# One PSUM bank for every small matmul, a third bank for the second score pass, and the sequence gate worked inside layer 1

## The chip, the cores and the metric

The kernel runs on one NeuronCore of a Trainium2 chip. The metric is the device time of one execution in microseconds (us). Every time below is of that one core.

## The reference, cut to what matters

```
x: 8 batches x 512 tokens x 128     mod = (silu(c) @ wmod) -> sa, ca, ga, sb, cb, gb
h = ln(x) * (1 + ca) + sa
x = x + ga * outer_attention(h)     # 16 heads of 8, scores from (h Wqk) . h, softmax over all 512
h = ln(x) * (1 + cb) + sb
y = h
for l in (0, 1):                    # a two-layer transformer on y
    y = y + causal_attention(ln1(y))          # 16 heads of 8
    g = ln2(y)
    l = 0: y = y + sum over the 2 best of 8 experts, chosen per TOKEN
    l = 1: y = y + sum over the 2 best of 8 experts, chosen per SEQUENCE from mean(g, tokens) @ gate_w
           expert(g) = gelu(g @ w1 + b1) @ w2 + b2     # 128 -> 512 -> 128
out = x + gb * y
```

## The kernel before, in words

Everything stays on one core, and each engine has its own hand-written queue; semaphores hold the queues together. There are three attention phases of eight batches each (the outer one, layer 0, layer 1), then the sequence experts. An attention phase runs one **body** per batch, of 16 steps `k`. In a step TensorE writes four *first* scores of the batch (L1737, head by head, so that VectorE can take the row maxima, L1360 under the causal mask or L1363 in the outer phase), and four *second* scores of an earlier step (L1752; the maxima are folded in, so ScalarE's exponentials, L1015, come straight out of PSUM). First scores run 8 steps (`LAG`) ahead of second ones; two steps (causal) or one (outer) after those come the weighted sums of the values (`weigh`, L1767). GpSimd masks the causal blocks between (L801). `sel` is 2 in the causal phases and 1 in the outer one. The tail of a batch falls into the body of the next.

PSUM has eight banks. First scores use banks 0 to 2, second scores banks 3 and 4 (`bank_k`, L387), weighted sums bank 5 (AV). Banks 6 and 7 (MA, MB) are for the small work on TensorE: transposes of the row maxima (`max_T`, L1664), of the normalised tokens and heads (`normed_T`, `heads_T`, both L1625), the projections (`project_q` L1678, `project_k` L1684, `project_v` L1691, `project_out` L1720), the selection of heads and denominators (`select_heads`, L1700) and the gates. A second score waits until the exponential of the score two places before it has emptied the bank:

```
wait(pe, s["exp_done"], b * UNITS + max(0, u + 1 - (5 - first_banks(ph))))
```

A small matmul calls `take("A")` or `take("B")` (L1631), which makes TensorE wait until the last user of that bank has been copied out. The copies are ScalarE's (hT L987, q and k L994, L996 and L1006, v L1026, yT L1032) or VectorE's (`copy_shift` L1383, head normalisation L1388 and L1392, residual add L1401).

In layer 0 the token gate of batch `i-2` is worked inside body `i`: GpSimd normalises (L705, L709), TensorE transposes (`route_T`), ScalarE scales (`route_affine`, L969), TensorE makes logits (`route_logits`, L1644), VectorE picks (ten pieces, `GATE_PIECES`), and TensorE counts the tokens ahead (`route_rank`, L1651 and L1654), for which GpSimd first adds up earlier counts (`route_before`, L717 and L720). In layer 1 a body only takes raw statistics of its finished batch (L1335). The **sequence gate** comes after the last residual add, for all eight batches in a row: aggregate (L1531), reciprocal deviations on GpSimd (L937, L939), normalise (L1537), transpose (L1625), scale and sum over the tokens (ScalarE L1136, into `hT_all`), logits (L1923), choice (L1541 to L1564, with one power on GpSimd, L941), spread over the partitions (L1925). Then SyncE reads the choice and loads each expert's weights (`fill_slots`, L601), and TensorE runs 16 experts (L1859, L1866).

SyncE's queue carries the split projections through DRAM into `stacks` and the shifted rows of maxima (L468, L476, L501).

Of the kernel before, what the change touches and what calls it, by code (L numbers as in the profile page):

```python
# [13 lines left out]
P = 128  # L14
EPS = 1e-5
# [20 lines left out]
def adaln_block(nc, x_in, params, Wv, bv, Wo, bo, ln1_w, ln1_b, ln2_w, ln2_b, wq, wk, wv, wo, bq, bk, bv2, bo2,  # L36
# [33 lines left out]
    with ExitStack() as ctx:  # L70
# [158 lines left out]
        seq_xn = [xn, y_sb]  # L229
        stats_all = sb("stats_all", [P, NB * TC, 6])  # L230
        mv_all = sb("mv_all", [P, NB * TC, 2])
        ve_all = sb("ve_all", [P, NB * TC])
        rstd_all = sb("rstd_all", [P, NB * TC])
# [19 lines left out]

        routed = nc.dram_tensor("routed_rows_dram", [ROWS, P], F32, kind="Internal").ap()
# [4 lines left out]
        MA, MB = banks[6], banks[7]  # L259
        HB = banks[0:4]  # L260
# [58 lines left out]
        for n in ("stats_done", "mv_chain", "xn_ready", "xT_ready", "hT_ready"):  # L319
# [10 lines left out]
            "mv_chain", "aggregated", "rstd_chain", "rstd_ready", "gate_chain",  # L330
# [10 lines left out]
        SLOT_DMAS = 4  # L341

# [44 lines left out]
        def bank_k(ph, u):  # L387
            return banks[first_banks(ph) + u % (5 - first_banks(ph))]
# [34 lines left out]
        def _(sp):  # L423
# [78 lines left out]

            def attention(ph):
# [13 lines left out]
                def run(follow=None):  # L517
# [7 lines left out]
                    def body(i, q, prev, cur, nxt):  # L525
# [4 lines left out]
                        next_ready("spill_q", i, q, cur, nxt)  # L530
                        if cur:
                            shift_rows(ph, i, q, 1)
# [3 lines left out]
                        if cur:  # L536
                            shift_rows(ph, i, q, 2)
                    batches(sp, ph, body)
# [47 lines left out]
            sp.wait_ge(seq["picked"], 1)  # L586

            def fill_slots(j):
                for slot in range(NSLOT):
# [4 lines left out]
                    sp.wait_ge(seq["picked"], 1)  # L594
# [9 lines left out]
            with sp.Fori(1, NB // 2) as j:  # L604
                fill_slots(j)


        @block.gpsimd
        def _(pool):
# [89 lines left out]
            def route_normalise(b, piece):  # L699

                t = route_xn[b % 2]
                if piece == 0:
                    wait(pool, x_rows_out[b % 2], b // 2 * (16 * 2 * TC) + (0 if b % 2 else FILLED) if b > 1 else 0)
                    wait(pool, tok["xT_ready"], R0 + b - 1 if b > 1 else 0)
                    pool.tensor_tensor(t, tokens(yr, b), mean_var2[:, :, 0:1].to_broadcast([P, TC, P]), ALU.subtract)\  # L705
# [21 lines left out]
            def route_scatter(b, n):  # L727

                c, m = n // 2, n % 2
                if n == 0:  # L730
# [6 lines left out]
                    .then_inc(x_rows_out[b % 2], 16)  # L737

# [4 lines left out]
            def attention(ph):  # L743
# [70 lines left out]
                def run(follow=None):  # L814
# [14 lines left out]
                    def body(i, q, prev, cur, nxt):  # L829

                        for k in range(STEPS):
# [25 lines left out]
                            if routed_at(ph, i, 1) and k == 15:  # L857
                                route_rstd(i - 1)
# [75 lines left out]
            wait(pool, layer[1].s["residual_done"], 2 * NB)  # L934

            wait(pool, seq["aggregated"], NB * TC)
# [1032 lines left out]
```

## Time and profile before

| | us |
|---|---|
| three runs | 1740.97, 1744.89, 1728.86 (median 1740.97) |
| the profiled execution | 1729.16, its span 1727.6 |
| TensorE busy: matmuls, weight loads | 1424.1 (82%), 727.2 (42%) |
| VectorE busy | 1155.5 (67%) |
| ScalarE busy | 948.2 (55%) |
| GpSimd busy | 731.1 (42%) |

The mean granted TensorE clock is 0.933 of full speed. Shares are of the whole span, which has stages with different limits; a body is read from its own window. PE stands for TensorE's matmuls, PEld for its weight loads, DVE for VectorE, ACT for ScalarE, POOL for GpSimd, SPq for SyncE's queue. Matmul ends are modelled, so consecutive matmuls overlap in the rows.

### The profile page before, as it was taken

What the parts mean: (1) busy time and instruction counts of PE and PEld (TensorE: products, weight loads), DVE (VectorE), ACT (ScalarE), POOL (GpSimd) and SP (SyncE); (2) the same over time, 40 slices, a digit from 0 to 9 for tenths busy, and PEclk for the clock granted to TensorE, in tenths of its full rate; (3) what the DMA queues carried; (4) which work ended last, traced back from release to release, by engine and by line L of the source; (5) the groups of instructions that cost most, each with busy time, mean ns of one, the idle gap of its engine ahead of it and who ended that gap; (6) DMA issues with size and microseconds to landing.
All of it is one profiled execution on the core that took longest, in us unless ns stands there. A gap on an engine that the chain in (4) does not pass through costs nothing. (4 is left out here: it accounts for less than half of the span.)

```text
span 1727.6 us, 34739 instructions
## 1 busy us (share of the span) xinstructions
PE 1424.1 (82%) x9799; PEld 727.2 (42%) x9799; DVE 1155.5 (67%) x3992; ACT 948.2 (55%) x2082; POOL 731.1 (42%) x880
## 2 busy tenths in 40 slices
PE   5688888888867998999995599915889999994996
PEld 2123333233223444444443588802344444442675
DVE  4688888998918889988882111107988998863343
ACT  2177677777744666665653355502656666662442
POOL 5213223232424457776656311066666655421122
PEclk9999999999988999998997799956999999996998
DMA  3643433334313332233300344324333333300331
GB/s 79 173 113 105 124 75 90 102 105 123 74 50 75 75 74 53 65 74 82 84 15 31 101 135 134 115 62 95 79 73 73 88 83 75 76 2 17 107 102 44
DMA packets 92496, 142.52 MB, mean 82 GB/s; under 512 B 15351, under 2 KB 79054, under 8 KB 87438
## 3 DMA queue, kind: packets, MB, share of 16 engines
q1 hardware_dynamic: 84046, 102.04, 25.6%
q0 software_dynamic: 8272, 38.42, 6.7%
q8 instruction: 74, 1.21, 0.3%
q14 instruction: 104, 0.85, 0.2%
HBM read 90.44 MB, written 66.85 MB: 91 GB/s over the span
## 5 line engine op out<-in xcount | busy, mean ns | idle before, releaser
L1015 ACT ACTIVATE work<-bank 128x512 f32<-128x512 f32 (+3 forms) x1536 | 677.5, 492 | 417.6 <-PE bank L1752 408.2
L1737 PE MATMUL bank<-stacks 48*128 48x512 bf16 (+4 forms) x1536 | 476.4, 342 | 81.2 <-DVE row_max L1360 34.8
L1360 DVE CUSTOM_DVE_ANT_0 bank<-bank,mask_q 128x512 f32<-128x512 f32 (+3 forms) x1024 | 480.0, 509 | 90.4 <-PE bank L1737 71.6
L1752 PE MATMUL bank<-stacks 50*128 50x512 bf16 (+4 forms) x1536 | 468.1, 337 | 68.9 <-ACT work L1015 50.2
L1363 DVE TENSOR_REDUCE row_max<-bank 128x1 f32<-128x512 f32 x512 | 324.0, 681 | 59.3 <-PE bank L1737 57.9
L1767 PE MATMUL bank<-work,Vt 128*32 128x512 f32 (+3 forms) x3072 | 334.8, 508 | 12.0 <-ACT av_sb L1021 7.6
L1752 PEld LDWEIGHTS bank<-stacks 128*128 128x128 bf16 (+1 forms) x1536 | 140.0, 100 | 422.4 <-ACT work L1015 323.8
L801 POOL TENSOR_SCALAR_AFFINE_SELECT work<-work 128x512 f32<-128x512 f32 x256 | 162.5, 635 | 300.4 <-ACT work L1015 299.4
L1737 PEld LDWEIGHTS bank<-stacks 112*128 112x128 bf16 (+1 forms) x1536 | 139.4, 98 | 176.1 <-DVE row_max L1360 80.2
L1360 DVE DVE_READ_ACCUMULATOR2_ANT row_max<- 128x1 f32 x1024 | 141.8, 138 | 0.1
L1513 DVE TENSOR_TENSOR work<-bank,qk_f 128x256 f32<-128x256 f32 x39 | 16.6, 425 | 151.0 <-PE bank L1889 151.0
L1767 PEld LDWEIGHTS bank<-work,Vt 128*32 128x32 f32 x3072 | 62.7, 109 | 113.1 <-issue 88.4
L1700 PEld LDWEIGHTS bank<-head_sel,av_sb 128*128 128x128 f32 x768 | 98.1, 199 | 15.5 <-issue 14.5
L1700 PE MATMUL bank<-head_sel,av_sb 128*128 128x36 f32 x768 | 101.0, 279 | 1.6 <-ACT av_sb L1021 1.6
L1124 ACT ACTIVATE work<-bank,cols 128x256 f32<-128x256 f32 x156 | 66.0, 472 | 65.3 <-PE bank L1904 65.3
L656 POOL TENSOR_SCALAR var_eps<-mean_var 128x4 f32<-128x4 f32 x32 | 7.4, 232 | 211.5 <-DVE mean_var L1183 210.4
L670 POOL TENSOR_TENSOR qk_f<-qk_f,q_parts 128x512 f32<-128x512 f32 x24 | 27.7, 1155 | 123.7 <-ACT q_parts L1004 105.9
L1889 PE MATMUL bank<-w_sb,work 128*128 x624 | 76.6, 276 | 3.5 <-ACT work L1124 3.5
L1146 ACT ACTIVATE work<-bank,w_sb 128x512 f32<-128x512 f32 x64 | 43.9, 687 | 61.4 <-PE bank L1859 61.1
L1904 PE MATMUL bank<-work 128*128 128x256 f32 x312 | 75.4, 386 | 1.8 <-ACT work L1114 1.8
L1889 PEld LDWEIGHTS bank<-w_sb,work 128*128 128x128 f32 x624 | 72.7, 192 | 5.1 <-issue 5.1
L688 POOL DMA_INDIRECT w_sb<-routed_rows_dram,place_now x64 | 62.4, 974 | 29.4 <-DMA routed_rows_dram<-work 16.1
(228 smaller groups left out, 1737.4 us busy)
## 6 DMA issues: line engine op xcount, KB each, us to landing
stacks<-q_parts_dram SPq DMA_DIRECT2D x48, 384.0 KB, 5.4
stacks<-k_parts_dram SPq DMA_DIRECT2D x48, 384.0 KB, 5.4
work<-in_L_ffn_e_w_dram POOLq DMA_DIRECT2D x39, 256.0 KB, 2.9
q_parts_dram<-q_parts SPq DMA_DIRECT2D x48, 192.0 KB, 2.7
w_sb<-in_L_ffn_e_w_dram SPq DMA_DIRECT2D x32, 256.0 KB, 2.9
q_parts_dram<-q_parts SPq DMA_DIRECT2D x48, 128.0 KB, 2.6
stacks<-shift SPq DMA_DIRECT2D x384, 2.0 KB
k_parts_dram<-k_parts SPq DMA_DIRECT2D x32, 192.0 KB
```

The source lines that it names most:

```text
L688: pool.indirect_dma_start(out=fetched[par][:, m, :], out_offset=None, in_=routed[:, :], in_offset=bass.IndirectOffsetOnAxis(ap=place_now[p ...
L801: pool.affine_select(out=block_, in_=block_, compare_op=ALU.is_ge, fill=0.0, base=0, pattern=[[0, HG], [1, P]], channel_multiplier=-1).the ...
L1015: act.activation(probs(ph, step)[:, second_head(ph, n), :], bank_k(ph, u)[:, 0:w], ACT.Exp, scale=SCALE).then_inc(s["exp_done"], 1)
L1124: act.activation(blk_hid[j % 2][:, f, :], HB[f][:, 0:BLK], ACT.Gelu, bias=cols[:, bass.ds(e * FC + (B1 + f), 1)]).then_inc(tok["gelu_done" ...
L1360: dve.tensor_tensor_reduce(bank_q(ph, v)[:, 0:w], bank_q(ph, v)[:, 0:w], mask_q[:, S - w:S], 1.0, NEG, ALU.add, ALU.max, row_max[:, at:at ...
L1363: dve.tensor_reduce(row_max[:, at:at + 1], bank_q(ph, v)[:, 0:w], AX_X, ALU.max)\
L1700: ins = pe.matmul(MB[:, c * 36:(c + 1) * 36], av_sb[g % 2][:, c * P:(c + 1) * P], head_sel[:, :], start=True, stop=True)
L1737: pe.matmul(bank_q(ph, v)[:, 0:w], queries[rows_, h // 2, c * P:(c + 1) * P], Ks[q][rows_, h // 2, 0:w], start=True, stop=True).then_inc(s ...
L1752: pe.matmul(bank_k(ph, u)[:, 0:S - lo], Ks[q][rows_, h // 2, c * P:(c + 1) * P], queries[rows_, h // 2, lo:S], start=True, stop=True).then ...
L1767: ins = pe.matmul(AV[32 * n:32 * n + 32, lo:S], Vt[q][:, c, g * HG + n, :], probs(ph, step)[:, n, :], start=(c == 0), stop=(c == TC - 1))
L1889: ins = pe.matmul(YB[j % 2][:, s_ * P:(s_ + 1) * P], blk_hid[j % 2][:, f, s_ * P:(s_ + 1) * P], w2_sb[:, bass.ds(e, 1), f, :].rearrange("p ...
L1904: pe.matmul(HB[f][:, 0:BLK], blk_w1[j % WSLOT][:, f * P:(f + 1) * P], blk_hT[j % 2], start=True, stop=True).then_inc(tok["hidden"], 1)
```

## The change

**Banks.** All small work goes through bank 7, now called MX, and `take()` waits for the last user of that one bank. Bank 6 becomes a third bank for second scores, which then wait for the exponential three places before.

**Order in a body.** Small matmuls and their copies are spread so that a step has few users of MX: the q copies of the causal phases move up to step 2 and those of k down to step 5, `project_v` to step `LAG + sel + 3`; of the token gate `route_T`, scaling and logits move to steps 3, 4 and 5 (from 5, 6, 7), the choice to steps 6 and 7 (from 8 and 9), and `route_before` with its power to step 7 (from 9), while `route_rank` stays at 9.

**Sequence gate.** In layer 1 a body takes statistics and their aggregate of its finished batch, GpSimd makes the deviation at step 15 and normalises at steps 0 and 1 of the next body, TensorE transposes at step 3 and ScalarE scales and sums at step 4. As `hT_all` shares memory with the attention, the first six results wait in two slots, are written to DRAM by SyncE and are read back in the last two bodies. The gate of the first seven batches (`HEAD`) is worked in the last body (steps 7 to 15). The eighth batch is finished inside the first group of experts, which then belongs to batches 0 and 1.

```
-            return banks[first_banks(ph) + u % (5 - first_banks(ph))]
+            return SCORE_K[u % len(SCORE_K)]
...
-                    wait(pe, s["exp_done"], b * UNITS + max(0, u + 1 - (5 - first_banks(ph))))
+                    wait(pe, s["exp_done"], b * UNITS + max(0, u + 1 - len(SCORE_K)))
...
-            def take(bank):
-                wait(pe, *freed[bank])
+            def take():
+                wait(pe, *freed["M"])
...
                 def project_q(b):
-                    take("A")
+                    take()
                     pe.wait_ge(s["hT_ready"], b + 1)
-                    pe.matmul(MA[:, :], ph.wq, hT[:, :], start=True, stop=True).then_inc(s["q_proj"], 1)
-                    freed["A"] = (s["q_copied"], b + 1)
+                    pe.matmul(MX[:, :], ph.wq, hT[:, :], start=True, stop=True).then_inc(s["q_proj"], 1)
+                    freed["M"] = (s["q_copied"], b + 1)
...
+                            if ph is layer[1] and i >= NB + 2 and k == 3:
+                                take()
+                                route_T(i - 2)
+                                freed["M"] = (tok["hT_ready"], R0 + i - 1)
+                            if ph is layer[1] and i == 2 * NB and k == 7:
+                                take()
+                                sequence_logits(0)
+                                freed["M"] = (seq["gate_chain"], 1)
+                            if ph is layer[1] and i == 2 * NB and k == 14:
+                                take()
+                                sequence_spread(0)
+                                freed["M"] = (seq["gate_chain"], 8)
...
-                                if k == 9:
+                                if k == 7:
                                     route_before(i - 2)
                                     route_gap(i - 2)
...
+                            if ph is layer[1] and i >= NB + 2 and k < 2:
+                                route_normalise(i - 2, k)
+                            if ph is layer[1] and i == 2 * NB and k == 9:
+                                sequence_gap(0)
-                            if routed_at(ph, i, 1) and k == 15:
+                            if ph is not outer and i >= ph.first_batch + 1 and k == 15:
                                 route_rstd(i - 1)
...
+            def spill_hidden(b):
+                sp.wait_ge(tok["hT_ready"], Q0 + b + 1)
+                sp.dma_start(hT_dram[b], w1_sb[:, 4 + b % 2, :]).then_inc(seq["hT_spilled"], 16)
+            def load_hidden(batches_):
+                sp.wait_ge(layer[1].s["scores_k"], (2 * NB - 1) * UNITS)
+                for b in range(*batches_):
+                    sp.wait_ge(seq["hT_spilled"], (NB - 2) * 16)
+                    sp.dma_start(hT_all[:, b * S:(b + 1) * S], hT_dram[b]).then_inc(seq["hT_loaded"], 16)
...
-                            if k == LAG + sel + 3 and prev and ph is layer[1]:
-                                sequence_stats(i - 1)
+                            if k == LAG + sel + 3 and prev and ph is not outer:
+                                route_stats(i - 1)
+                            if ph is layer[1] and i == 2 * NB and k in SEQ_GATE:
+                                sequence_gate(0, SEQ_GATE.index(k))
...
-            dve.wait_ge(layer[1].s["residual_done"], 2 * NB)
-            dve.wait_ge(seq["mv_chain"], NB * TC)
-            for n in range(NB * TC):
-                dve.bn_aggr(mv_all[:, n, :], stats_all[:, n, :]).then_inc(seq["aggregated"], 1)
-            dve.wait_ge(seq["rstd_ready"], 1)
...
```

TensorE's queue from the end of the last attention body to the first expert, before. `head_sel` is head selection, `y_sb` under `ident` the transpose of the heads, `wo_sb` the output projection; `xn` and `y_sb` in the eight rows after it hold normalised batches of the sequence gate.

```order
L1700 MATMUL bank<-head_sel,av_sb 128x36 x4
L1625 MATMUL bank<-ident,y_sb 128x128 x4
L1720 MATMUL bank<-wo_sb,yT 128x128 x4
L1625 MATMUL bank<-ident,xn 128x128 x4
...
L1625 MATMUL bank<-ident,y_sb 128x128 x4
L1923 MATMUL bank<-gate_sb,hsum 8x8
L1925 MATMUL bank<-seq_both,ones_all 128x32
L1859 MATMUL bank<-stacks,w_sb 128x512 x8
```

The gate stands whole behind the output projection. TensorE's queue at the same place after the change:

```order
L1692 MATMUL bank<-gate_sb,hsum 7x8
L1813 MATMUL bank<-work,Vt 32x256 x4
L1813 MATMUL bank<-work,Vt 32x128 x4
L1746 MATMUL bank<-head_sel,av_sb 128x36 x4
L1655 MATMUL bank<-ident,y_sb 128x128 x4
L1766 MATMUL bank<-wo_sb,yT 128x128 x4
L1700 MATMUL bank<-seq_both,ones_all 128x14 x2
L1917 MATMUL bank<-stacks,w_sb 128x512 x8
L1655 MATMUL bank<-ident,w_sb 128x128 x4
L1924 MATMUL bank<-w_sb,work 128x128 x16
```

Between the output projection and the first expert eight transposes and the logits have gone; one spread of seven batches is left, and the transpose of the eighth batch stands behind the first experts' matmuls.

GpSimd's queue from late in one layer-1 body to early in the next, before. L660 and L663 normalise a coming batch, L688 fetches rows of layer 0's experts, L801 masks.

```order
L660 TENSOR_TENSOR xn<-yr,mean_var 128x512
L801 AFFINE_SELECT work<-work 128x4x128
L688 DMA w_sb<-routed_rows_dram,place_now 128x128
L663 TENSOR_TENSOR xn<-xn,rstd 128x512
L801 AFFINE_SELECT work<-work 128x512
L688 DMA w_sb<-routed_rows_dram,place_now 128x128
L801 AFFINE_SELECT work<-work 128x4x128
L688 DMA w_sb<-routed_rows_dram,place_now 128x128
```

Here two whole-tile operations (L660, L663) share the queue with fetches and masks. GpSimd's queue at the same place after the change:

```order
L680 TENSOR_TENSOR xn<-xn,rstd 128x512
L827 AFFINE_SELECT work<-work 128x512
L705 DMA w_sb<-routed_rows_dram,place_now 128x128
L712 TENSOR_SCALAR var_eps<-mean_var 128x4
L714 TENSOR_TENSOR rstd<-var_eps,minus_half 128x4
L827 AFFINE_SELECT work<-work 128x4x128
L705 DMA w_sb<-routed_rows_dram,place_now 128x128
L725 TENSOR_TENSOR w_sb<-yr,mean_var 128x512
L827 AFFINE_SELECT work<-work 128x4x128
L705 DMA w_sb<-routed_rows_dram,place_now 128x128
L729 TENSOR_TENSOR w_sb<-w_sb,rstd 128x512
```

Four instructions (L712, L714, L725, L729) have come in among the fetches and masks.

## Rows read from the trace of the kernel before

**Rows 1.** Windows: us, busy us of each engine (count), granted clock, DMA share, GB/s.

```profile
305.03:410.00 104.97, 90.97 (x662) 31.45 (x660) 94.65 (x202) 77.61 (x146) 31.51 (x34) 1.00 0.39 102
...
648.40:697.13 48.73, 43.98 (x350) 21.91 (x349) 43.62 (x193) 30.94 (x76) 35.81 (x45) 1.00 0.29 69
...
747.03:799.66 52.63, 48.08 (x350) 24.32 (x349) 43.72 (x194) 31.20 (x76) 35.60 (x46) 0.90 0.34 75
...
1357.56:1402.60 45.04, 42.39 (x334) 20.24 (x333) 41.90 (x171) 29.98 (x75) 29.99 (x36) 1.00 0.37 84
...
1567.91:1598.10 30.19, 8.88 (x36) 6.05 (x37) 13.31 (x82) 6.83 (x16) 6.31 (x3) 0.56 0.11 24
```

**Rows 2.** Waits in two outer bodies, 305.03 to 410: total us, times, longest.

```profile
PEld bank L1752 <- ACT work L1015: 38.5, 58, 1.0
...
PE bank L1752 <- ACT work L1015: 9.9, 18, 1.0
...
DVE row_max L1363 <- PE bank L1737: 7.1, 18, 0.7
```

**Rows 3.** Waits in two layer-0 bodies, 648.40 to 747.03.

```profile
PEld bank L1752 <- ACT work L1015: 18.0, 37, 0.8
...
DVE bank L1360 <- PE bank L1737: 8.6, 16, 1.1
...
PE bank L1654 <- POOL before L720: 2.6, 2, 1.3
...
PE bank L1752 <- ACT work L1015: 0.6, 2, 0.3
```

**Rows 4.** Waits in three layer-1 bodies, 1357.56 to 1492.7.

```profile
PEld bank L1752 <- ACT work L1015: 30.9, 65, 0.8
...
DVE bank L1360 <- PE bank L1737: 10.3, 20, 0.7
```

**Rows 5.** Timeline of one outer step: start, us, operation, idle before it.

```profile
314.63 0.39 PE L1752 MATMUL bank<-stacks 50*128 50x512 bf16 x1 [0.47 <-ACT work L1015]
...
316.51 0.39 PE L1752 MATMUL bank<-stacks 50*128 50x512 bf16 x1
...
316.94 0.60 ACT L1015 ACTIVATE work<-bank 128x512 f32<-128x512 f32 x1 [0.72 <-PE bank L1752]
```

**Rows 6.** Window of 5 us in a layer-0 body; columns as in Rows 1.

```profile
785.00:790.00 5.00, 4.21 (x20) 1.83 (x20) 2.30 (x14) 1.21 (x4) 1.58 (x4) 0.50 1.02 204
```

**Rows 7.** Groups by form, 648 to 748: busy us, mean ns of one.

```profile
L996 ACT ACTIVATE qk_f<-bank,cols_regrouped 128x512 f32<-128x512 f32 x4 | 2.8, 692 | 0.0
...
L1374 DVE SCALAR_TENSOR_TENSOR shift_tok<-row_max,mask_q 128x16 bf16<-128x16 f32 x8 | 7.3, 918 | 0.4
...
L1183 DVE BATCH_NORM_AGGREGATE mean_var<-stats 128x2 f32<-128x6 f32 x16 | 1.5, 156 | 0.3
...
L709 POOL TENSOR_TENSOR w_sb<-w_sb,rstd 128x512 f32<-128x512 f32 x2 | 2.1, 1045 | 0.0
```

**Rows 8.** Timeline of layer 0 where VectorE and GpSimd meet.

```profile
765.27 1.27 POOL L765 TENSOR_TENSOR yr<-yr,bias_row 128x512 f32<-128x512 f32 x1
...
765.87 2.41 DVE L1374 SCALAR_TENSOR_TENSOR shift_tok<-row_max,mask_q 128x16 bf16<-128x16 f32 x1
```

**Rows 9.** Timeline at the end of step 0 of a layer-1 body.

```profile
1458.22 0.41 DVE L1383 COPY shift<-bank 8x512 bf16<-8x512 bf16 x1
...
1458.81 0.60 PE L1625 MATMUL bank<-ident,xn 128*128 128x128 f32 x4
```

**Rows 10.** Timeline from the last residual add to the first expert.

```profile
1567.22 0.69 DVE L1401 TENSOR_TENSOR yr<-bank,yr 128x512 f32<-128x512 f32 x1 [4.18 <-PE bank L1720]
...
1589.90 0.14 DVE L1551 TENSOR_SCALAR denom<-gap_exp 8x1 f32<-8x1 f32 x1 [0.52 <-POOL gap_exp L941]
...
1591.50 0.15 DVE L1564 COPY seqB<-bank 128x16 f32<-128x16 f32 x1
...
1598.10 2.93 PE L1859 MATMUL bank<-stacks,w_sb 128*128 128x512 f32 x3 [6.73 <-DMA Vt<-in_L_ffn_e_b_dram]
```

More of the change, by code:

```diff
@@ L259, in adaln_block @@
         MA, MB = banks[6], banks[7]
+        MX = banks[7]
+        SCORE_K = (banks[3], banks[4], banks[6])
         HB = banks[0:4]
@@ L530, in body @@
                         next_ready("spill_q", i, q, cur, nxt)
+                        if ph is layer[1] and NB + 2 <= i < 2 * NB:
+                            spill_hidden(i - NB - 2)
                         if cur:
@@ L537, in body @@
                             shift_rows(ph, i, q, 2)
+                        if ph is layer[1] and i >= 2 * NB - 1:
+                            load_hidden((0, 2) if i < 2 * NB else (2, NB - 2))
                     batches(sp, ph, body)
@@ L583, in _ @@
             run1()
-            sp.wait_ge(seq["picked"], 1)
+            sp.wait_ge(tok["finished"], NB)
+            sp.wait_ge(layer[1].s["av_done"], (2 * NB - 1) * STEPS)
             def fill_slots(j):
+                sp.wait_ge(seq["picked"], 2 if isinstance(j, int) and j else 1)
                 for slot in range(NSLOT):
@@ L1131, in _ @@
             run1()
-            act.wait_ge(layer[1].s["residual_done"], 2 * NB)
-            for b in range(NB):
-                act.wait_ge(seq["xT_ready"], Q0 + b + 1)
-                act.activation(hT_all[:, b * S:(b + 1) * S], (MA, MB)[b % 2][:, :], ACT.Identity, bias=cols[:, LN2B + 1:LN2B + 2],
-                               scale=cols[:, LN2W + 1:LN2W + 2], accum_out=hsum[:, b:b + 1]).then_inc(seq["hT_ready"], 1)
+            act.wait_ge(layer[1].s["av_done"], 2 * NB * STEPS)
             def seq_experts(j):
@@ L1258, in route_stats @@
                 for piece in range(TC + 1):
-                    statistics(piece, yr, b, stats2, mean_var2, tok["mv_chain"], tok["stats_done"], R0 + b)
+                    statistics(piece, yr, b % NB, stats2, mean_var2, tok["mv_chain"], tok["stats_done"], R0 + b)
             def gate_step(ins):
@@ L1329, in attention @@
                 s = ph.s
-                def sequence_stats(b):
-                    settled(s["residual_done"], b + 1)
-                    for c in range(TC):
-                        dve.bn_stats(stats_all[:, bass.ds((b - ph.first_batch) * TC + c, 1), :].rearrange("p o s -> p (o s)"),
-                                     tokens(yr, b - ph.first_batch, c)).then_inc(seq["mv_chain"], 1)
                 STATS_STEPS = (3, 5, 6, 7, 9)
@@ L1583, in seq_apply @@
                     ins.then_inc(seq["accumulated"], 1)
+                    if isinstance(j, int) and slot < 3:
+                        sequence_gate(1, slot)
             seq_apply(0)
@@ L1915, in _ @@
             run1()
-            pe.wait_ge(layer[1].s["residual_done"], 2 * NB)
-            for b in range(NB):
-                pe.wait_ge(seq["xn_ready"], Q0 + b + 1)
-                wait(pe, seq["hT_ready"], Q0 + b - 1 if b > 1 else 0)
-                transposed((MA, MB)[b % 2], seq_xn[b % 2]).then_inc(seq["xT_ready"], 1)
-            pe.wait_ge(seq["hT_ready"], Q0 + NB)
-            pe.matmul(MA[0:NB, 0:E], hsum[:, :], gate_sb[:, 1, :], start=True, stop=True).then_inc(seq["logits_ready"], 1)
-            pe.wait_ge(seq["both_ready"], 2)
-            pe.matmul(MB[:, 0:4 * NB], ones8[:, :], seq_both[:, :, :, :].rearrange("p m b k -> p (m b k)"),
-                      start=True, stop=True).then_inc(seq["both_B"], 1)
+            pe.wait_ge(layer[1].s["max_done"], 2 * NB * UNITS)
+            pe.wait_ge(layer[1].s["exp_done"], 2 * NB * UNITS)
+            pe.wait_ge(layer[1].s["av_copied"], 2 * NB * G)
             def seq_body(j):
```

263 lines of the change are left out of this document (151 added, 112 removed).

## The prediction, made before the changed kernel had run

> **What bounds the kernel now.** I read the windows of single bodies first, then the waits inside them, then short timelines, and the stretch behind the last body by itself. The windows [rows 1] show that no engine alone fills a body. Two outer bodies take 104.97 us, 52.5 each; VectorE is busy 94.65 of them, TensorE 90.97. A layer-0 body of 48.73 has TensorE at 43.98 and VectorE at 43.62, a layer-1 body of 45.04 has 42.39 and 41.90. So 3 to 7 us of a body are lost in handing over, and VectorE's busy time is the floor below which this change cannot bring it, as it takes no maxima away.
>
> The waits tell what the handing over is. TensorE's weight loads wait for the exponential that empties a second-score bank, 38.5 us in two outer bodies [rows 2], 18.0 in two of layer 0 [rows 3], 30.9 in three of layer 1 [rows 4]; those loads carry the matmul queue with them, so the first scores behind them come late, and VectorE waits for first scores: 7.1, 8.6 and 10.3 us in the same stretches, or 3.55, 4.3 and 3.4 per body. The two views of TensorE differ: by the matmul rows the same wait is only 9.9 us in two outer bodies [rows 2] and 0.6 in two of layer 0 [rows 3]. Matmul ends are modelled, so the truth lies between; that is the main uncertainty here. One outer step shows the pattern [rows 5]: a second score starts at 314.63 after waiting for ScalarE, the next step's first one at 316.51, and ScalarE, which had nothing queued, then waits 0.72 for it.
>
> The stretch from the end of the last residual add (1567.22 + 0.69 = 1567.91) to the first expert matmul at 1598.10 [rows 10] is 30.19 us long, and no engine is busy for half of it [rows 1].
>
> All sums below are made on the profiled execution, 1729.16 us, and moved to the median of the runs, 1740.97, at the end by their ratio, 1.0068.
>
> **The tail: -20.** Statistics, deviations, eight transposes and the choice for seven batches move into layer 1. What still hangs on the last residual is VectorE's second gate piece (queued behind that residual), four statistics with their aggregate, the spread and two copies. I estimate 2.4 us for these: the same end of the gate before lasts from 1589.90 to the copy at 1591.50 + 0.15 [rows 10], 1.75, and statistics that take 0.65 stand between. From that copy to the first expert matmul passes 6.45 (1591.65 to 1598.10), SyncE's reading of the choice and the first weight loads, which stays. So 2.4 + 6.45 = 8.9 replaces 30.2, a gain of 21.3. The eighth batch's transposes, logits and spread now stand in TensorE's queue among the experts, where TensorE has no idle time; a transpose of four blocks like [rows 9] takes 0.60, and with two small matmuls I take 1.2 off. Bounds: -17 if SyncE finds its loads later in the queue, -22 if nothing is exposed.
>
> **Outer phase: -17.** With three banks a second score waits for an exponential that is one place older. In the step of [rows 5] TensorE stood 0.47 us for a bank and ScalarE later 0.72 us for work, each waiting for the other; the third bank lets the first second score go out without the wait, first scores follow earlier, and VectorE's wait of 3.55 us per body shrinks. Its floor is 8 x 3.55 = 28; nothing at all is the other end. I take 60%, nearer to the weight-load view (19 us per body) than to the matmul view (5), since VectorE's rows speak of delayed first scores too: 17. Small matmuls of an outer body (q, v, heads, output) keep more steps between them than in the causal ones, so I put no loss here.
>
> **Layer 0: -20.** Three terms. The rank matmul waits 1.3 us for GpSimd's counts in each gated body (2.6 in two) [rows 3]; these are now added two steps ahead, which hides them: about -9 over the seven or eight gated bodies. After that wait the granted clock fell to 0.50 in one body [rows 6], the lower of its two levels (1.2 GHz of 2.4), and that body took 52.63 against 48.73 [rows 1]; I count one such body, -4. The third bank frees part of VectorE's 4.3 us per body: 8 x 1.4 = -11. Against that stand new waits on MX: 8 x 0.5 = +4. Bounds: nothing to -35 (VectorE's waits to zero, rank wait gone).
>
> **What MX costs.** Each user waits for the copy of the last one. The closest pair in a body is at the end of step 0: the copy of the maxima runs from 1458.22 to 1458.63, the transpose of the next batch starts at 1458.81 [rows 9], so 0.18 us are to spare and that pair costs nothing. The next close ones are the q copies behind the projection at step 1 with head selection at step 2, and logits behind the scaling at step 5; the copies take 0.69 us each [rows 7], so a late one costs a fraction of that, and I take 0.5 per body for them all. Both ends: nothing, or every ScalarE copy fully exposed, 8 x 0.69 = 5.5 per causal body.
>
> **Layer 1: 0.** The third bank gives as in layer 0, 60% of 3.4 us, 8 x 2 = -16. Against it: four aggregates of 0.16 us [rows 7] per body on the engine nearest its bound, with their waits 0.4 x 8 = 3; MX waits 0.5 x 8 = 4; and GpSimd's added work. That is a deviation and two normalising passes of 1.04 each [rows 7], 3.4 us per body with the small one, among masks and fetches. Masks and fetches queued behind them come up to a microsecond later, and a mask is used two steps after its exponential, so this alone is covered. But where GpSimd's operations run back to back, VectorE's small operation on two inputs stood still: 2.41 us for one that starts behind a GpSimd operation of 1.27 [rows 8], and 0.92 on the mean over layer 0 [rows 7]. Three such more in each of the four or five bodies with fetches would be some 2 us per body, +9. Bounds: -20 and +20. Spilling 256 KB and reading it back rides on SyncE between shifts of maxima, whose second group is needed four steps later; it costs nothing unless the scaling at step 4 is late, when shifts queued behind it would hold TensorE's second scores.
>
> The Trainium skill, "SBUF — State Buffer", section "Who interferes with whom", says that a VectorE instruction with two SBUF inputs and a GpSimd instruction that reads SBUF exclude each other, whichever came first holding the ports for its whole length; the row agrees, as the operation ends only when GpSimd's does. By that rule every new pass can block a VectorE operation with two SBUF inputs (finishing tokens too), and the sum would be about +10 worse than mine if each one did.
>
> **The sum.** -20 - 17 - 20 + 0 = -57: 1672 on the profiled scale, 1684 on the median.
>
> **The rivals.** (a) The third bank gives nothing, because the wait passes on to VectorE's maxima or to MX: for it speaks the matmul view, 0.3 us per body in layer 0; against it 3.4 to 4.3 us of VectorE's waits. Only the tail is left: 1709, 1720 on the median. (b) Slower: MX serialises. If half of the copies lie exposed, 2.8 us in 16 causal bodies and 1.7 in 8 outer ones (five copies of 0.69) make +58, and less the tail +38: 1767, 1779 on the median. It decides from a net loss of 1.5 us per body over 24 bodies, (20 + 17) / 24. Against it speaks the spread of users over steps of 3 us, longer than any copy. (c) Short TensorE stalls at MX bring the clock down in more bodies: 3.9 us each [rows 1]; eight more give +31, so 1703, 1715 on the median. For it: the fall in [rows 6] began with a wait of 1.3 us. (d) The bodies fall to VectorE's busy time: 47.3, 43.6 and 42.3 (41.90 and aggregates) against 52.5, 48.73 and 45.04, 8 x (5.2 + 5.1 + 2.7) = 104, with the tail -124; coming within 0.75 us of that floor in each of 24 bodies leaves -106: 1623, 1634 on the median. Against it: VectorE would have to find its next input ready nearly every time. (e) GpSimd's added work blocks VectorE in all of layer 1: +12 on my sum, 1684, 1696 on the median.
>
> The Trainium skill, "TensorE: Matmul & The Clock Gate", section "A second HAM failure mode: psum-queue depth-cycling", reports a kernel whose cycling through PSUM banks left TensorE idle often enough for the clock to swing between its levels. That is case (c) with its time.
>
> **How the numbers follow.** My forecast has 0.50, (a) 0.15, (b) 0.08, (c) 0.10, (d) 0.10, (e) 0.07. The runs before spread over 0.9%, so about 1% is what a measurement can tell from no change. Faster by more: the forecast, (d) and (e) whole, (c) 0.08 and (a) 0.05, in all 0.80; within 1%: 0.10 of (a) and 0.02 of (c), 0.12; slower 0.08. The range leaves out (b), most of (d) and a little of (a): 1640 to 1730. That takes in the sum with layer 0 at -35 and layer 1 at -12 below, and no gain in the outer phase and layer 0 above.
>
> **What would show it.** First expert matmul about 9 us behind the last residual add: the tail. Waits of second scores on exponentials, and VectorE's waits on first scores, both down by more than half in the outer bodies: the third bank; if only the former fall, (a). Outer bodies near 50 us, layer 0 near 46 to 47, layer 1 near 45. No wait of the rank matmul on GpSimd. New rows "TensorE waits for" a copy of q, k, v or a gate's scaling, over 1.5 us per body: (b). Windows with the clock at 0.5 inside bodies: (c). The small VectorE operation of [rows 8] above 0.9 us on the mean in layer 1: (e). The forecast is wrong if the bodies do not shorten at all, or if layer 1 grows by more than 20 us.

## The result and the profile after

The changed kernel takes 1718.1 us (median of 20 runs, 1700.7 to 1736.4) against 1737.2 for the kernel before (20 runs, 1725.2 to 1756.8): a ratio of 0.987, 95% interval 0.985 to 0.990, so about 22 us faster. 1684 had been forecast, 57 us faster. The ratio is taken over the fast runs alone, so that it says 22 us where the two medians differ by 19. The profiled execution took 1720.8 (span 1719.2), only 8.4 less than the one of before. The pair shows less than the ratio because the profile before (1729.2) lies below the median of its kernel, and one stretch of the profile after ran at a low clock (below). Differences between two profiles are therefore read by stage, and small ones with care: one kernel profiled twice (experiments 1 and 11) took 285.2 and 282.9 us in the six bodies of layer 0, and 287.4 and 288.6 in those of layer 1.

| from residual add to residual add, profiled, us | before | after | forecast |
|---|---|---|---|
| outer phase, six bodies | 319.1 | 306.3 | -2.1 each |
| outer phase, last half body | 47.6 | 56.6 | |
| layer 0, six bodies | 297.0 | 289.9 | -2.5 each |
| layer 1, six bodies | 274.9 | 293.8 | 0 |
| last residual add to first expert | 30.2 | 9.3 | -21.3 |

The six outer bodies and the tail came as forecast. Layer 0 gave 7 us where some 15 had been forecast for these six bodies, layer 1 lost 19, the last half of the outer phase 9. Outside the table, the stretch between the bodies of the two layers went from 326.6 to 331.1 and the last half body of layer 1 from 32.9 to 35.7.

The windows of the changed kernel that answer to [rows 1] (columns as there): two outer bodies, two of layer 0, one of layer 1 and the gap ahead of the experts.

```profile
296.40:396.80 100.40, 90.47 (x664) 31.48 (x660) 95.38 (x203) 76.88 (x147) 31.48 (x34) 1.00 0.42 106
639.80:688.30 48.50, 43.27 (x353) 21.84 (x348) 43.69 (x194) 30.66 (x77) 36.01 (x46) 1.00 0.35 78
738.30:786.40 48.10, 43.35 (x356) 21.84 (x348) 43.42 (x193) 30.78 (x77) 35.59 (x46) 1.00 0.35 79
1354.20:1405.60 51.40, 43.94 (x344) 21.47 (x336) 45.04 (x175) 30.97 (x78) 33.83 (x40) 0.97 0.35 79
1578.79:1588.06 9.27, 1.01 (x5) 0.96 (x5) 2.19 (x17) 0.00 (x0) 3.34 (x4) 0.50 0.39 98
```

VectorE's busy time in the layer-1 body rose from 41.90 to 45.04, and the body with it. Now the waits that answer to [rows 2] (total us, times, longest), two outer bodies of the changed kernel:

```profile
PEld bank L1798 <- ACT work L1049: 27.7, 40, 0.8
PE bank L1798 <- ACT work L1049: 3.6, 6, 1.0
DVE row_max L1432 <- PE bank L1783: 3.1, 10, 0.7
```

All three fell by a quarter to two thirds, VectorE's from 7.1 to 3.1, which is the 2 us per body. By the matmul rows and by VectorE's both fell by more than half, the sign that the prediction had named for the third bank; the weight loads' wait fell by 28% only. The two layer-0 bodies of the changed kernel that answer to [rows 3]:

```profile
PEld bank L1798 <- ACT work L1049: 13.6, 25, 0.8
DVE bank L1429 <- PE bank L1783: 7.4, 16, 0.9
...
PE bank L1798 <- DMA stacks<-shift: 2.8, 2, 1.7
```

The wait of the rank matmul on GpSimd is gone. In its place second scores wait for a DMA, the rows of shifted maxima; over six layer-0 bodies that is 9.5 us, none in six bodies before. Three layer-1 bodies, for [rows 4]:

```profile
PEld bank L1798 <- ACT work L1049: 24.0, 47, 0.8
DVE bank L1429 <- PE bank L1783: 16.2, 28, 1.5
...
PE bank L1798 <- DMA stacks<-shift: 5.2, 3, 1.9
```

VectorE waits longer for first scores here than before (16.2 against 10.3), although weight loads wait less. The timeline shows how the DMA came late. Kernel before, end of a layer-0 body (start, us, operation): SyncE stacks k, then VectorE copies the third group of maxima, and 0.5 us later SyncE sends it. The first row is the copy of the second group.

```profile
681.83 0.39 DVE L1383 COPY shift<-bank 8x512 bf16<-8x512 bf16 x1
...
694.80 0.78 SPq L476 DMA_DIRECT2D stacks<-k_parts_dram  x2
695.48 0.41 DVE L1383 COPY shift<-bank 8x512 bf16<-8x512 bf16 x1
...
695.97 1.29 SPq L501 DMA_DIRECT2D stacks<-shift  x2
```

Changed kernel, the same place of the same body: the maxima are copied at 685.96, but SyncE is still waiting for the k that it wrote to DRAM; it stacks k at 688.65 and sends the maxima 3.6 us after their copy had begun. TensorE stands 1.70 us for them.

```profile
675.69 0.41 DVE L1452 COPY shift<-bank 8x512 bf16<-8x512 bf16 x1
...
685.96 0.41 DVE L1452 COPY shift<-bank 8x512 bf16<-8x512 bf16 x1
...
688.65 0.78 SPq L475 DMA_DIRECT2D stacks<-k_parts_dram  x2
689.54 1.29 SPq L500 DMA_DIRECT2D stacks<-shift  x2
...
696.30 0.39 PE L1798 MATMUL bank<-stacks 128*128 128x512 bf16 x1 [1.70 <-DMA stacks<-shift]
```

From the copy of the second group to the stacking of k SyncE took 13.0 us in both kernels (681.83 to 694.80, 675.69 to 688.65). The third group was copied 13.7 us after the second before the change, and 10.3 after it, so that it now comes ahead of k and waits.

The starts of these copies, one for each four steps, cut a body into quarters (mean of six bodies, us):

| | steps 0 to 4 | 4 to 8 | 8 to 12 | 12 to 0 |
|---|---|---|---|---|
| layer 0 before | 12.5 | 10.6 | 14.6 | 11.7 |
| layer 0 after | 12.7 | 13.0 | 10.2 | 12.8 |
| layer 1 before | 13.5 | 10.7 | 11.1 | 11.4 |
| layer 1 after | 15.2 | 11.9 | 10.1 | 12.6 |

Steps 8 to 12 lost the rank wait, part of the token gate and `project_v`, and got 4.4 us shorter in layer 0; steps 4 to 8, to which k and the gate moved, got 2.4 longer; and 1.1 came back at step 0, where the DMA is waited for. In layer 1 steps 0 to 4 grew most, by 1.7; GpSimd's new passes stand there.

The tail of the changed kernel, which answers to [rows 10]: 9.27 us from the residual's end to the first expert.

```profile
1578.10 0.69 DVE L1470 TENSOR_TENSOR yr<-bank,yr 128x512 f32<-128x512 f32 x1 [3.73 <-PE bank L1766]
...
1580.83 0.15 DVE L1396 COPY seqB<-bank 128x14 f32<-128x14 f32 x1
...
1588.06 7.51 PE L1917 MATMUL bank<-stacks,w_sb 128*128 128x512 f32 x12 [7.42 <-DMA Vt<-in_L_ffn_e_b_dram]
```

### The profile page after: what moved, and what is told of

It reads as the page before. It is cut to its first block and busy times, and to the rows that moved or that the text cites. A ratio compares the mean times of both kernels' runs of the same rounds, so it can differ in the third digit from the quotient of the medians.

```text
span 1719.2 us, 34788 instructions
## 1 busy us (share of the span) xinstructions
PE 1426.2 (83%) x9807; PEld 723.6 (42%) x9807; DVE 1155.4 (67%) x3973; ACT 940.8 (55%) x2082; POOL 754.8 (44%) x911
## 3 DMA queue, kind: packets, MB, share of 16 engines
q1 hardware_dynamic: 85774, 105.19, 26.4%
## 5 line engine op out<-in xcount | busy, mean ns | idle before, releaser
L1798 PE MATMUL bank<-stacks 50*128 50x512 bf16 (+4 forms) x1536 | 460.1, 342 | 55.4 <-DMA stacks<-shift 29.0
L1813 PE MATMUL bank<-work,Vt 128*32 128x512 f32 (+3 forms) x3072 | 344.2, 521 | 16.0 <-ACT av_sb L1055 12.9
L1746 PEld LDWEIGHTS bank<-head_sel,av_sb 128*128 128x128 f32 x768 | 97.0, 198 | 20.5 <-issue 12.6
L945 POOL DMA_DIRECT2D work<-in_L_ffn_e_w_dram x39 | 21.0, 541 | 126.6 <-PE bank L1962 126.6
```

What stands on the lines that cost most here:

```text
L1746: ins = pe.matmul(MX[:, c * 36:(c + 1) * 36], av_sb[g % 2][:, c * P:(c + 1) * P], head_sel[:, :], start=True, stop=True)
L1798: pe.matmul(bank_k(ph, u)[:, 0:S - lo], Ks[q][rows_, h // 2, c * P:(c + 1) * P], queries[rows_, h // 2, lo:S], start=True, stop=True).then ...
L1813: ins = pe.matmul(AV[32 * n:32 * n + 32, lo:S], Vt[q][:, c, g * HG + n, :], probs(ph, step)[:, n, :], start=(c == 0), stop=(c == TC - 1))
```

## The experiments

Twelve runs follow, of eleven kernels. Times below are medians; ratios are to the kernel before on the same chip. The length of a stage is read from one profile each, so that differences of some 2 us in it are not told apart.

**1. The queue order.**

```
+                        if cur:
+                            shift_rows(ph, i, q, 2)
                         next_ready("stack_k", i, q, cur, nxt)
-                        if cur:
-                            shift_rows(ph, i, q, 2)
```

> The changed kernel with one edit: on SyncE the third group of shifted maxima is issued ahead of the stacking of the next batch's k, not behind it. Queue theory: in the changed kernel that group waits behind the k split, which GpSimd's earlier gate work has pushed back, and costs second scores 9.5 us in layer 0 and 9.6 us in layer 1; it should fall to under 2 us in each, layer 0 and layer 1 together 12 to 20 us shorter than in the changed kernel, and the whole at 0.976 to 0.981 of the kernel before. Rival, the wait is only passed on to the maxima or to the shared bank: the DMA wait goes, but the bodies stay within 4 us in all, ratio 0.985 to 0.989.

Measured: 1701.5 us, ratio 0.978 (0.975 to 0.981). Layer 0 fell from 289.9 to 285.2, layer 1 from 293.8 to 287.4, together 11.0 us, just under the 12 that had been the least expected (12.2 when this kernel ran again as experiment 11). The wait on the shift is gone, and first scores wait for the stack of k in its place; six layer-0 bodies of this kernel:

```profile
PE bank L1783 <- DMA stacks<-k_parts_dram: 6.7, 6, 1.3
```

So SyncE's queue held the gain back, and the edit leaves a smaller wait behind.

**2. Two banks for second scores.**

```
-        SCORE_K = (banks[3], banks[4], banks[6])
+        SCORE_K = (banks[3], banks[4])
```

> The changed kernel with second scores back on two banks (3 and 4), bank 6 unused, all else as changed. Third-bank theory: outer bodies go back from 50.6 to 53 us or more (16 to 22 us over the phase), layer 0 and layer 1 lose 1 to 2 us per body, so 25 to 45 us over the changed kernel, ratio to before 1.00 to 1.013. Rival, the third bank matters only where ScalarE is nearly full, in the outer phase: 16 to 20 us there, under 5 us in the causal phases together, ratio 0.995 to 1.0. Rival, the last half of the outer phase, which lost 9 us in the changed kernel with the clock at 0.50, loses it because of the third bank: with two banks the clock there is above 0.9.

Measured: 1737.1 us, ratio 0.996 (0.993 to 1.000). Windows of this kernel: six outer bodies, the last half of the outer phase, six bodies of layer 0 and of layer 1.

```profile
145.04:461.44 316.40, 279.68 (x1986) 99.56 (x1982) 287.34 (x607) 235.42 (x441) 101.69 (x106) 0.99 0.38 97
461.44:519.41 57.97, 47.15 (x224) 15.88 (x216) 14.98 (x39) 28.68 (x54) 10.36 (x9) 0.62 0.27 73
...
609.85:896.78 286.93, 260.81 (x2088) 130.32 (x2080) 255.66 (x1138) 182.91 (x452) 195.16 (x252) 0.99 0.31 69
...
1262.87:1560.72 297.85, 265.09 (x2016) 125.78 (x2008) 256.24 (x1009) 183.50 (x458) 168.94 (x201) 0.95 0.31 69
```

And of the changed kernel:

```profile
142.06:448.36 306.30, 275.69 (x1986) 95.68 (x1982) 286.36 (x608) 232.29 (x441) 101.68 (x106) 0.99 0.39 100
448.36:504.96 56.60, 46.12 (x224) 15.43 (x216) 14.92 (x39) 28.24 (x54) 10.34 (x9) 0.66 0.29 77
...
592.17:882.10 289.93, 259.94 (x2088) 131.68 (x2080) 255.07 (x1138) 181.59 (x452) 195.11 (x252) 0.98 0.31 68
...
1249.30:1543.06 293.76, 259.56 (x2016) 126.72 (x2008) 255.05 (x1009) 182.00 (x458) 169.10 (x201) 0.96 0.31 70
```

The third bank is worth 1.7 us per outer body, nothing in layer 0 (two banks were 3 us shorter), 0.7 per body in layer 1. The rival came nearer than the theory: under 5 us in the two causal phases together, as it said (1.1), but 10.1 in the outer bodies and not 16 to 20. ScalarE is fuller in the outer windows, at 77 of 100 us, than in layer 0 with 31 of 48; that this is the reason is not shown, as layer 1, with 31 of 51, has some gain and layer 0 none. The low clock in the last half of the outer phase stands with two banks too, so the third bank is not its cause.

**3. and 4. Either part alone.** One kernel has the banks and the order, with the sequence gate behind layer 1 as before; the other has the old banks and order and only the gate moved. The cut is from the second.

```
+                            if ph is layer[1] and i >= NB + 2 and k == 5:
+                                take("A")
+                                route_T(i - 2)
+                                freed["A"] = (tok["hT_ready"], R0 + i - 1)
...
+                                if n == 1 and k == 6 and ph is layer[1] and i >= NB + 2:
+                                    sequence_affine(i - NB - 2)
```

> Only the banks and the order in a body are changed; the sequence gate stands behind layer 1 as before. Theory that the losses of layer 1 come from the gate's work in its bodies: outer phase 16 us shorter than before, layer 0 about 9 us shorter, layer 1 equal or up to 5 us shorter, the tail as before; ratio 0.983 to 0.990. Rival, the losses in layer 1 come from the shared bank and the order: layer 1 is 10 to 20 us longer than before here too, ratio 0.990 to 1.0.

> Only the sequence gate is moved into layer 1, with the banks and the order of before (its transposes and scaling at the places where layer 0 has them, its two small gate matmuls in bank 7). If the losses of layer 1 are the gate's: layer 1 is 10 to 18 us longer than before, the first expert stands 9.3 us behind the last residual add (30.2 before), so the gain of 21 is mostly given back, ratio 0.992 to 1.0. Rival, the gate alone costs layer 1 little (under 6 us) and the losses come with the shared bank: ratio 0.988 to 0.992.

Measured: banks alone 1726.1 us, ratio 0.991 (0.988 to 0.995); gate alone 1732.2, ratio 0.998 (0.995 to 1.001). Layer 1 with the banks alone, then with the gate alone:

```profile
1249.46:1537.81 288.35, 255.58 (x1992) 124.00 (x1984) 245.86 (x986) 177.01 (x446) 147.77 (x177) 0.95 0.30 65
```

```profile
1265.44:1548.61 283.17, 258.57 (x2006) 123.34 (x2002) 252.35 (x1010) 182.32 (x457) 168.82 (x201) 0.98 0.32 72
```

Before it was 274.9. So both cost layer 1: the banks and the order 13 us, with 11.6 us of waits on the shifted maxima (4.7 before), the gate 8 us, with 8.1 more of VectorE's busy time (244.2 before). Of the first kernel's 13 us, some 9.5 stand in its third and fourth bodies, 50.3 and 50.7 us at a granted clock of 0.93 where they had been 45.0 and 46.4 at 1.00; whether the lower clock or the waits came first is not shown. The first kernel's rival came in, 10 to 20 us longer in layer 1; its outer bodies were 14 us shorter and layer 0 was 5, less than the 16 and 9 expected. The second kernel's ratio lies in the range of the theory, its loss in layer 1 between theory (10 to 18) and rival (under 6). The gate's 21 us at the tail are largely given back.

**5. and 6. An earlier split on GpSimd** of q and k into the parts that SyncE writes, one step ahead, alone and with the queue order of the first experiment.

```
+                            if 2 <= k < 5:
+                                next_ready(("q", k - 2), i, q, cur, nxt)
+                            if 5 <= k < 8:
+                                next_ready(("k", k - 5), i, q, cur, nxt)
...
-                            if 3 <= k < 6:
-                                next_ready(("q", k - 3), i, q, cur, nxt)
-                            if 6 <= k < 9:
-                                next_ready(("k", k - 6), i, q, cur, nxt)
```

> The changed kernel with GpSimd's three split operations of q and of k one step earlier (steps 2 to 4 and 5 to 7) and ahead of the token gate's work in a step; SyncE's order as changed. Theory of the k chain: copy of k, split, write to DRAM, stacking and then the shifted maxima form one chain into the next body, which the later k copies and the gate work on GpSimd have lengthened by some 3 us; one step earlier takes 2 to 3 us off it, so the DMA wait of second scores on the shifted maxima falls from about 9.5 us per causal phase to under 2, and layer 0 and layer 1 together get 10 to 20 us shorter than in the changed kernel: ratio to before 0.976 to 0.982. Rival, only the queue order matters and the split is not on the chain: no change, ratio 0.986 to 0.990.

> Both edits, the split one step earlier and the third group of shifted maxima ahead of the stacking of k. Theory of the k chain: with the shift first, first scores still waited 6.7 us in layer 0 and 7.3 in layer 1 for the stack of k; that wait goes too, and the kernel is 5 to 12 us faster than with the shift alone: ratio 0.971 to 0.976. Rival, VectorE's maxima bind the bodies by then: within 3 us of the shift alone, ratio 0.977 to 0.980.

Measured: alone 1715.1 us, ratio 0.989 (0.984 to 0.994); with the order 1702.4, ratio 0.984 (0.978 to 0.989). The expectation for the split alone failed, and its rival's ratio came in: the wait on the shift stayed at 8.9 us in each causal phase. k lay ready 5.9 us before SyncE wrote it in the second body of layer 0 (678.4 to 684.3), since in SyncE's queue that write stands behind the second group of maxima and the stacking of q. So in that kernel GpSimd's split was not what k waited for. The expectation for both edits failed as well: first scores still waited 6.0 us in layer 0 and 6.7 in layer 1 for the stack of k, and the ratio lies above both ranges. Layer 0 was 2 to 5 us shorter than with the order alone (experiments 1 and 11) and layer 1 6 to 7 us longer, of which some 4 are the finishing of tokens on VectorE (experiment 8): 29.8 us of it against 25.9.

**7. The same with two banks.**

> As the kernel with both edits, but second scores on two banks. It measures the third bank where no DMA chain hides it. Theory that VectorE's maxima are what the causal bodies wait for: the third bank is worth 10 us in the outer phase and under 4 us in each of layer 0 and layer 1, so this kernel is 10 to 18 us slower than the one with both edits. Rival, the third bank was hidden behind the DMA chain only: it is worth 8 to 12 us in each causal phase, 26 to 36 us in all.

Measured: 1723.5 us, ratio 0.994 (0.991 to 0.997), 21 us slower than with three banks, where 10 to 18 had been expected; in profiles 10.9 us longer in six outer bodies, 0.0 in layer 0, 4.2 in layer 1. So the third bank is worth nothing in layer 0 even where no shift is waited for, and the rival, 8 to 12 us in each causal phase, is out.

**8. Narrow passes on GpSimd** for the sequence gate. On top of both edits of the sixth experiment, GpSimd normalises 8 of 128 columns; the kernel leaves out the other 120, so that its gate gets other inputs than the reference's.

```
+                    w = P if b < NB else 8
-                    pool.tensor_tensor(t, t, rstd2[:, :].unsqueeze(2).to_broadcast([P, TC, P]), ALU.mult)\
+                    pool.tensor_tensor(t[:, :, 0:w], t[:, :, 0:w], rstd2[:, :].unsqueeze(2).to_broadcast([P, TC, w]), ALU.mult)\
```

> As the kernel with both edits, but GpSimd's two normalising passes for the sequence gate in layer 1 cover 8 of 128 columns, so that the gate of layer 1 gets inputs that are not normalised; all else is done. Theory that these passes hold VectorE's operations on two inputs: layer 1 gets 6 to 12 us shorter than with both edits, VectorE's busy time there falls by 1 us per body or more. Rival, the passes are covered: layer 1 within 3 us.

Measured: 1695.2 us, ratio 0.977 (0.971 to 0.982). Layer 1 took 285.1 us against 294.8 with both edits, 9.6 less, and VectorE's busy time there fell by 9.3 us. The groups of layer 1 by form (busy us, mean ns) name the operation that is held up: finishing the tokens of layer 0's experts, a VectorE operation with two inputs in SBUF at steps 1 and 2, where GpSimd now normalises at steps 0 and 1. Before, changed, with both edits, and with narrow passes besides:

```profile
L1248 DVE SCALAR_TENSOR_TENSOR yr<-w_sb,weight_all,yr 128x128 f32<-128x128 f32 x32 | 14.2, 444 | 0.0
```

```profile
L1281 DVE SCALAR_TENSOR_TENSOR yr<-w_sb,weight_all,yr 128x128 f32<-128x128 f32 x32 | 26.0, 813 | 0.0
```

```profile
L1281 DVE SCALAR_TENSOR_TENSOR yr<-w_sb,weight_all,yr 128x128 f32<-128x128 f32 x32 | 29.8, 932 | 0.0
```

```profile
L1284 DVE SCALAR_TENSOR_TENSOR yr<-w_sb,weight_all,yr 128x128 f32<-128x128 f32 x32 | 15.0, 468 | 0.0
```

With the banks alone this operation takes 12.9 us in layer 1, with the gate alone 24.7, so it comes with the gate.

**9. The k chain moved up** in the outer phase and layer 0: early split, k written directly behind q, the shift ahead of the stacking; layer 1 as in the first experiment.

```
                         next_ready("spill_q", i, q, cur, nxt)
+                        if ph is not layer[1]:
+                            next_ready("spill_k", i, q, cur, nxt)
```

> The changed kernel with the shift ahead of the stacking of k in all phases (as the first of the experiments); in the outer phase and layer 0 also GpSimd's split one step earlier, and SyncE writes k to DRAM directly behind q, ahead of the second group of shifted maxima, in place of behind it. Theory that SyncE's order is the chain: with the split early alone k lay ready 5.6 us before SyncE wrote it; now the wait of first scores on the stack of k in layer 0 (6.0 to 6.7 us in six bodies) falls under 1 us, layer 0 bodies come to 46.5 us (48.0 with the shift alone), 7 to 12 us over the phase: ratio to before 0.970 to 0.976. Rival, VectorE's maxima take over: the DMA wait goes and the bodies stay above 47.5, ratio 0.976 to 0.981.

**10. The queue order in the kernel before.**

> The kernel before with one edit, the third group of shifted maxima ahead of the stacking of the next k. If the queue was slack before the change: only the 4.7 us wait of layer 1 goes, ratio 0.995 to 0.999. Rival, the order of the queue was worth as much before as after the change: 12 us or more, ratio under 0.993.

**11. The first experiment again.**

> The first experiment again, on the chip of these runs, to compare with: ratio 0.975 to 0.982.

Measured on one chip: 1691.8 us, ratio 0.974 (0.971 to 0.978); 1750.0, ratio 1.006 (1.003 to 1.009); 1699.9, ratio 0.978 (0.976 to 0.981). The moved chain kept its wait in layer 0, against the expectation:

```profile
PE bank L1790 <- DMA stacks<-k_parts_dram: 8.5, 6, 1.7
```

The stacking now stood behind the shift, whose maxima come later than k. The ninth's ratio lies in the range expected of it by luck: the wait that was to go had stayed, and its middle bodies took 47.6 to 48.1 us, not 46.5. And the order that helps the changed kernel hurts the kernel before, against both its expectations: its maxima are copied late, so that k waits behind them (six layer-0 bodies):

```profile
PE bank L1737 <- DMA stacks<-k_parts_dram: 7.6, 5, 1.6
```

In both, the entry that stands behind the later one in SyncE's queue pays. In layer 0 before the change TensorE waited for neither.

**12. k stacked first again** in the outer phase and layer 0, all else as in the ninth. The cut is against the ninth.

```
+                        if ph is not layer[1]:
+                            next_ready("stack_k", i, q, cur, nxt)
                         if cur:
                             shift_rows(ph, i, q, 2)
-                        next_ready("stack_k", i, q, cur, nxt)
+                        if ph is layer[1]:
+                            next_ready("stack_k", i, q, cur, nxt)
```

> As the kernel with the k chain moved up (split and writing of k early in the outer phase and layer 0, shift first in layer 1), but in the outer phase and layer 0 SyncE now stacks k ahead of the third group of shifted maxima again, as k is in DRAM before that group's maxima are copied. Theory that the later of the two in SyncE's queue pays: with the shift first, the stack of k waited behind it and first scores lost 8.5 us in layer 0; with k stacked first both are in time, the wait falls under 2 us, layer 0's bodies come to 46.5 and that phase is 5 to 9 us shorter than there: ratio to before 0.969 to 0.973. Rival, VectorE's maxima bind: the wait goes and the bodies stay within 0.3 us of 47.5, ratio 0.973 to 0.977.

Measured: 1686.0 us, ratio 0.970 (0.968 to 0.973), the lowest of all, though its interval touches the ninth's. No DMA wait is left in layer 0, but its six bodies take 279.6 us against 281.2 in the ninth, 1.5 less and not 5 to 9: the middle ones stayed at 47.6 to 48.1, near the 47.5 of the rival. So 8.5 us of waits gave 1.5 us of time. The ratio lies in the range of the theory all the same, but not for its reason: of the 9.6 us between the two profiles 8 lie outside layer 0. The last half of the outer phase and layer 0 of this kernel:

```profile
444.09:486.20 42.11, 33.10 (x224) 12.63 (x216) 14.94 (x40) 28.14 (x54) 10.35 (x9) 0.95 0.34 85
573.57:853.19 279.62, 256.44 (x2088) 130.06 (x2080) 252.09 (x1137) 181.87 (x452) 194.52 (x252) 1.00 0.34 70
```

## Why the prediction was wrong in size

The direction was right; the gain was 22 us where 57 had been forecast. Three steps failed: the third bank's gain in the causal phases, priced at -11 and -16, was 0 and 4; the chain on SyncE was put at nothing, and 9.5 us in each of the two layers were spent waiting for it; and layer 1, put at 0, lost 19 us. By its steps:

- **The tail, -20:** right. 30.2 us became 9.3 (8.9 forecast), and the experts take 1.6 longer (1.2 forecast).
- **Outer phase, -17:** right for the bodies, 2.1 us each, near the 60% of VectorE's wait that was taken (56% of it went). The bank alone gives 1.7 to 1.8 of the 2.1 (experiments 2 and 7). The last half body lost 9 us in the profile of the changed kernel at a clock of 0.66; the kernel of the first experiment took 52.5 us there at 0.66 and, in the eleventh, 42.1 at 0.95. What sets the clock there stays open.
- **Layer 0, -20:** wrong. The rank wait did go, 8.0 us over six bodies, and no body's granted clock was under 0.96 there, against 0.90 in the one of 52.63. But "the third bank frees part of VectorE's 4.3 us per body", -11, was 0 in the second and seventh experiments. VectorE's wait for first scores there was no longer with two banks (21.5 us over six bodies) than with three (25.3). The view of the matmul rows, 0.3 us per body [rows 3], came nearer than the weight loads' 9 us: going from two banks to three took 14.5 us off the matmuls' waits in six outer bodies (25.2 to 10.7) for 10.1 us of time, and 1.6 in layer 0 for none, while the weight loads' waits fell by 26.4 and 10.5 us.
- **What was left out of the sum:** the chain on SyncE. The prediction moved k's copies down and the gate up and looked for spare time on MX, not for how long SyncE takes from one group of maxima to the next; of shifts held up in that queue it spoke for the spilled results alone. Steps 8 to 12 got shorter than that chain, 10.3 us against 13.0 in the body shown, and 9.5 us in layer 0 and 9.6 in layer 1 (4.7 before) were spent waiting for it. Experiments 1, 10, 11 and 12 show that the order in this queue decides who waits. The length of a wait is not its price: in the twelfth, 8.5 us of them were worth 1.5.
- **Layer 1, 0:** wrong, +19. The third bank gives 4 us and not 16. The gate's work on GpSimd costs VectorE about what was forecast (8 to 10 us in experiments 4 and 8, +9 plus aggregates in the sum), but not at the small operation of [rows 8], whose mean fell from 394 to 333 ns in layer 1: it falls on finishing the tokens, which went from 14.2 to 26.0 us. The rest of the 13 us of the banks and order, beyond the 7 of longer waits on the shift, is not resolved. With the 2.8 us of the last half body, layer 1 stands at the edge of the +20 that the prediction had set as its bound.
- **MX at 0.5 us per body:** not contradicted; in six layer-0 bodies TensorE's matmuls wait 2.0 us for k's copies and 1.0 for a maxima copy to free the bank.

Of the rivals, (a) with 0.15 came nearest in time, 1720 against 1718, but by luck: the bank and the order gave 13 us in the outer phase, and layer 1 took them back. (e) was part of it. (b) and (d) did not happen. For (c), seven of the twelve causal bodies had a mean clock under 1.00, as many as before, but in layer 1 four in place of two; the one long low stretch lies in the last half of the outer phase.

The Trainium skill, "SBUF — State Buffer", section "Who interferes with whom", which the prediction cited, named the class of operation that was hit, VectorE with two SBUF inputs against a GpSimd instruction that reads SBUF. The rows of finished tokens agree: 444 ns before, 813 with GpSimd's passes beside them, 932 with both edits and 468 with the passes narrowed. The operation of [rows 8] does not end with the GpSimd operation shown there, at 766.54, but at 768.28, 0.04 us behind the last of two more that followed it without a gap; it was held over three GpSimd operations, and not over one:

```profile
767.09 1.15 POOL L670 TENSOR_TENSOR qk_f<-qk_f,q_parts 128x512 f32<-128x512 f32 x1
```

## What to carry to other kernels

A step that is made shorter runs against every chain of DMAs with a fixed length beside it: before putting a gain into the sum, measure that chain from its first copy to the matmul that needs it, and see what stands behind what in the issuing queue. Here the waits of weight loads were no measure of the time to be won, and neither was VectorE's wait in layer 0; the matmul rows came nearer. Test what a bank is worth in each stage by itself. When work is put on GpSimd, look at which VectorE operations with two inputs in SBUF stand in the same steps.

## What the runs showed of the hardware that was not expected

The last half of the outer phase, in which TensorE comes to have only second scores and weighted sums left, took 42.1 us at a granted clock of 0.95 and 52.5 at 0.66 in two profiles of one kernel (experiments 11 and 1); over all profiles it took 41.9 us at 0.96 to 58.5 at 0.62. And swapping the same two entries of SyncE's queue took 0.9% off the changed kernel and added 0.6% to the kernel before.
